# Inverse of image 0 beside the modes of image 1, products folded by matmuls, statistics in SBUF

## What was changed

The inverse of image 0, its additions and its statistics move from the layer 2 block into `modes_phase`. There the products of an image are made per image and brought into the order that the inverse needs by 16 matmuls with a constant matrix of 0, 1 and -1 (`folded`), in place of the trip through DRAM; those of image 0 come ahead of the modes of image 1, those of image 1 within the inverse of image 0. All chunks of image 0 are loaded in one go. The statistics of the images stay in SBUF from block to block. The core of the diff:

```diff
--- before.py
+++ after.py
...
-                sp.wait_ge(grp_ready, n + 2)
-                sp.dma_start(image(stats, n).rearrange("b c s -> (b c) s"), grp_o[0:C, :]).then_inc(grp_stored, 16)
...
-            if second:
-                for q in range(0, 8, 2):
-                    row_spectra(0, 0, q)
-                pe.wait_ge(gs_cleared, 1)
-                pe.wait_ge(gs_ready, 1)
-                for g in range(NGI):
-                    if g == NGI // 2:
-                        pe.wait_ge(gs_cleared, 3)
-                    inverse_bank(0, g)
-                    if g in (2, 4, 6, 8):
-                        row_spectra(0, 1, g - 2)
...
-            if second:
-                for q in range(0, 8, 2):
-                    copy_spectra(0, 0, q)
-                for g in range(NGI):
-                    if by_pool(0, g):
-                        act.wait_ge(y_ready, g + 1)
-                        if g >= 4:
-                            act.wait_ge(y_added_pool, g // 2 - 1)
-                        nc.scalar.activation(moved(g), yps[:, g % 3], ACT.Copy).then_inc(y_moved, 1)
-                    if g in (2, 4, 6, 8):
-                        copy_spectra(0, 1, g - 2)
...
                 dve.wait_ge(ostat, n * HC + 4)
-                dve.wait_ge(grp_stored, n * 16)
                 dve.sem_inc(passed, 1)
-                mean(c, cp, agg_o, ost, grp_o)
+                of = stats[:, max(n - 1, 0)]
+                mean(c, cp, agg_o, ost, of)
                 dve.wait_ge(p2v, cp.next())
-                chained(c, v.tensor_copy(grp_o[:, 1:2], sm[:, 1:2]))
-                dve.sem_inc(grp_ready, 1)
+                chained(c, v.tensor_copy(of[:, 1:2], sm[:, 1:2]))
 
...
-            early = 0 if second else NG
-            input_banks(0, 0, 0, early)
-            prepare(c)
-            input_banks(0, 0, early, NGI)
+            if second:
+                prepare(c)
+                dve.sem_inc(istat, 1)
+            else:
+                input_banks(0, 0, 0, NG)
+                prepare(c)
...
+        fold = sb("fold", [P, 3, FW])
+        moved_rows = sb("moved_rows", [P, 2, GK, W])
+        spectra = [t[:].rearrange("p f c w -> p (f c w)").rearrange("p (h c) -> p h c", c=C) for t in xh]
...
-            for j in range(NCH // 2):
-                load_chunk(sp, src, 0, xa0, xa0_loaded, j)
-            sp.wait_ge(prod_act, 2)
-            sp.wait_ge(prod_dve, 2)
-            for j in range(4):
-                here = slice(C * j, C * j + QUAD * 2 * NB)
-                sp.dma_start(scratch[j], prod[here].rearrange("p n c -> p (n c)")).then_inc(prod_stored, 16)
-            sp.wait_ge(prod_stored, 64)
-            for j in range(4):
-                of = scratch[j].rearrange("p (a m) -> a p m", a=4)
-                to = ordered[4 * j:4 * j + 4].rearrange("a k r b y c -> a (k r b) (y c)")
-                sp.dma_start(to, of).then_inc(ordered_ready, 16)
-            for j in range(NCH // 2, NCH):
+            for j in range(NCH):
...
                 if n:
-                    pe.wait_ge(x4_ready, n)
+                    pe.wait_ge(g_act, 8)
...
+            def products(b):
+                pe.wait_ge(x4_ready, b + 1)
+                if b == 0:
+                    pe.wait_ge(w_dve, 2)
+                    pe.wait_ge(w_act, 2)
+                w = wm[:, W_PAD:W_PAD + W_ALL].rearrange("p (o x y c) -> p x y o c", o=C, x=M, c=2 * QUAD)
+                of = x4[:].rearrange("p n k r b -> p n (k r) b")
+                for a in range(NQ // 4):
+                    for j in range(4):
+                        x, y4 = 4 * j + a // 4, a % 4
+                        ins = nc.tensor.matmul(prod_ps[C * j:C * j + QUAD * 2, a], of[:, 4 * x + y4, :, b],
+                                               w[:, x, y4, :, 0:2], start=True, stop=True)
+                ins.then_inc(prod_ready, 1)
+            def folded(b):
+                pe.wait_ge(prod_cleared, 1)
+                pe.wait_ge(prod_act, 2 * (b + 1) + 2 * b)
+                if b == 0:
+                    pe.wait_ge(prod_dve, 2)
+                rows = prod[:].rearrange("p (a y) (o c) -> p a y o c", a=4, c=2)
+                for t in range(2):
+                    for a in range(4):
+                        for c in range(2):
+                            k = (0, 1)[t] if c == 0 else (2, 0)[t]
+                            ins = nc.tensor.matmul(fold_ps[:, t], fold[:, k, 3 - a:3 - a + P], rows[:, a, :, :, c],
+                                                   start=a == 0 and c == 0, stop=a == 3 and c == 1)
+                ins.then_inc(fold_ready, 1)
+            def row_spectra(half, q0, q1):
+                for q in range(q0, q1):
+                    i = 8 * half + q
+                    if i >= 2:
+                        pe.wait_ge(g_act, i - 1)
+                    if 2 <= i < 10:
+                        pe.wait_ge(g_dve, i - 1)
+                    nc.tensor.matmul(tps[:, 2 + q % 2, 0], tt[0][:, 4 * q:4 * q + 4], eh[:, half * H // 2:(half + 1) * H // 2],
+                                     start=True, stop=True).then_inc(g_ready, 1)
+            def inverse_bank(g):
+                if g % (NGI // 2) == 0:
+                    pe.wait_ge(spectra_cleared, 2 + 2 * (g // (NGI // 2)))
+                    pe.wait_ge(g_act, 8 * (g // (NGI // 2)) + 8)
+                    pe.wait_ge(g_dve, 8)
+                if g >= 4:
+                    if by_pool(g - 4):
+                        pe.wait_ge(y_moved, (g - 4) // 2 + 1)
+                    else:
+                        pe.wait_ge(y_added, (g - 4) // 2 + 1)
+                for r in range(GK):
+                    row = (GK * g + r) * S % (H // 2)
+                    ins = nc.tensor.matmul(cps[:, g % 4, r * W:(r + 1) * W], spectra[g // (NGI // 2)][:, row:row + S], ew[:],
+                                           start=True, stop=True)
+                ins.then_inc(y_ready, 1)
             columns(0, range(4))
             turned(0)
+            row_modes(0)
             columns(1, range(2))
-            row_modes(0)
-            columns(1, range(2, 4))
+            products(0)
+            folded(0)
+            columns(1, range(2, 3))
+            pe.wait_ge(inverse_loaded, 32)
+            pe.wait_ge(tt_act, 2)
+            pe.wait_ge(tt_dve, 2)
+            row_spectra(0, 0, 8)
+            columns(1, range(3, 4))
             turned(1)
-            row_modes(1)
-            pe.wait_ge(x4_ready, NB)
-            pe.wait_ge(w_dve, 2)
-            pe.wait_ge(w_act, 1)
-            w = wm[:, W_PAD:W_PAD + W_ALL].rearrange("p (o x y c) -> p x y o c", o=C, x=M, c=2 * QUAD)
-            for a in range(NQ // 4):
-                for j in range(4):
-                    x, y4 = 4 * j + a // 4, a % 4
-                    ins = nc.tensor.matmul(prod_ps[C * j:C * j + QUAD * 2 * NB, a], x4[:, 4 * x + y4].rearrange("p k r b -> p (k r b)"),
-                                           w[:, x, y4, :, 0:2], start=True, stop=True)
-            ins.then_inc(prod_ready, 1)
             pe.wait_ge(lstm_loaded, 16 * 4)
+            pe.wait_ge(turn_dve, 4)
             nc.tensor.transpose(small[0:C, 0], w2raw[:], ident[:])
             for j in range(2):
                 ins = nc.tensor.transpose(small[0:C, 1 + j], w1raw[:, :, j], ident[:])
             ins.then_inc(lstm_turned, 1)
-        def evacuate(eng, copy, n, mine, col_done, turn_done):
-            for k in range(2):
-                nb = 2 * mine + k
-                eng.wait_ge(col_ready, 4 * n + nb + 1)
-                copy(col[:, nb], cps[:, nb]).then_inc(col_done, 1)
+            row_modes(1)
+            for g in range(NGI):
+                inverse_bank(g)
+                if g in (2, 4, 6, 8):
+                    if g == 2:
+                        pe.wait_ge(lstm_used, 1)
+                    row_spectra(1, g - 2, g)
+                if g == 9:
+                    products(1)
+                if g == 14:
+                    pe.wait_ge(g_act, 16)
+                    folded(1)
...
+        def evacuate_products(eng, copy, b, js, done):
+            eng.wait_ge(prod_ready, b + 1)
+            if b == 0:
+                eng.wait_ge(prod_cleared, 1)
             for j in js:
-                here = slice(C * j, C * j + QUAD * 2 * NB)
+                here = slice(C * j, C * j + QUAD * 2)
                 copy(prod[here], prod_ps[here]).then_inc(done, 1)
+        def unfold(eng, copy, b, ks, done):
+            eng.wait_ge(fold_ready, b + 1)
+            for k in ks:
+                to = tt[b][0:C].rearrange("p o t (y k) -> p k t y o", k=QUAD)[:, k]
+                copy(to, fold_ps[C * k:C * (k + 1)].rearrange("p t (y o) -> p t y o", y=M // QUAD)).then_inc(done, 1)
+        SPLIT = W_ALL * 3 // 4
...
-            evacuate(act, copy, 0, 0, col_act, turn_act)
+            for nb in range(2):
+                evacuate_columns(act, copy, 0, nb, col_act)
+            evacuate_turned(act, copy, 0, 0, turn_act)
             act.wait_ge(w_loaded, 16)
```

(161 more changed lines are left out.)

118 lines of the change are left out of this document (40 added, 78 removed).

## What the kernel has to compute

```python
def _gn(v, G=16, eps=1e-5):          # mean and variance over 2 channels x 256 x 256
    ...
    return ((g - m) / jnp.sqrt(s + eps)).reshape(v.shape)

# layer 0: 3 x 3 convolution with binarised weights
out = lax.conv_general_dilated(x, where(weight > 0, 1., -1.), ...) / DIV
# layer 1: 16 x 16 lowest Fourier modes, mixed over the channels
x_ft = jnp.fft.rfft2(x)
corner = jnp.einsum('bixy,ioxy->boxy', x_ft[:, :, :16, :16], w1c)
return jnp.fft.irfft2(out_ft.at[:, :, :16, :16].set(corner), s=(h, w))
# layer 2: 3 x 3 depthwise convolution, its kernels predicted from the pooled image
hdn = jax.nn.relu(x.mean(axis=(2, 3)) @ w1 + b1)
kernels = (hdn @ w2 + b2).reshape(b, NK, K, K)
# layer 3: row LSTM over skewed columns, 256 steps
```

## Where the time went without the edit

| what | value |
| --- | --- |
| time, median of 3 runs | 1431.84 us (1429.99 to 1433.66) |
| time of the profiled execution | 1426.61 us |
| its span, slowest core (of all 8 cores) | 1424.8 us (1414.6 to 1424.8) |
| TensorE busy | 1039.3 us, 73% |
| VectorE busy | 828.0 us, 58% |
| ScalarE busy | 667.2 us, 47% |
| GpSimd busy | 44.1 us, 3% |
| DMA, both ways | 126.88 MB, mean 89 GB/s |
| first instruction of `modes_phase` | 243.26 us |
| first instruction of the layer 2 block | 343.72 us |
| first instruction of the LSTM block | 649.32 us |

### One profiled run, no edit

One profiled execution on the slowest core, in us unless ns is written; L12 is line 12 of the kernel. 1 busy time (PEld: TensorE's weight loads), 2 busy tenths in 40 slices (PEclk: granted clock), 3 DMA queues, 4 the chain that ended last, 5 costly groups with the idle time before them and its releaser, 6 DMA issues.

```text
span 1424.8 us, 18783 instructions; the slowest of 8 cores (1414.6 to 1424.8 us)
## 1 busy us (share of the span) xinstructions
PE 1039.3 (73%) x6472; PEld 707.7 (50%) x6472; DVE 828.0 (58%) x2632; ACT 667.2 (47%) x1926; POOL 44.1 (3%) x45
## 2 busy tenths in 40 slices
PE   0499996661879899995677666667888777777772
PEld 0233332341644343335666666667777666666661
DVE  4466333354644464333445665666877777887883
ACT  0143342403536633441333333336776776776773
POOL 0000000002420000000000000000000000000000
PEclk9999998665989999997999999999998998999995
DMA  9597594969922224447980303030300300301204
GB/s 195 112 248 190 122 300 91 266 154 160 203 65 61 58 59 97 104 98 135 201 152 1 60 1 60 1 60 1 60 2 1 60 1 11 50 1 25 36 1 59
DMA packets 241310, 126.88 MB, mean 89 GB/s; under 512 B 140128, under 2 KB 240032, under 8 KB 241184
## 3 DMA queue, kind: packets, MB, share of 16 engines
q1 hardware_dynamic: 230352, 119.62, 40.8%
q0 software_dynamic: 1408, 4.49, 1.2%
q10 hardware_dynamic: 9456, 1.57, 0.8%
HBM read 70.56 MB, written 50.59 MB: 85 GB/s over the span
## 4 chain that ended last, share of the span: by engine, by line
DVE 24%; ACT 13%; PE 11%; issue 4%; DMA 2%; SPq 0%; DVEq 0%
PE sums_ls L1226 8%; ACT gate_ls L1249 7%; DVE ig_ls L1326 5%; DVE hid_ls L1339 5%; DVE cell_ls L1329 5%; DVE fc_ls L1323 4%; ACT tc_ls L1261 4%; DVE chunk_ls L1371 2%; DMA img_ls<-x 2%; PE sums_ls L1201 1%; PE sums_ls L1211 1%; ACT hid_ls L1257 1%; DVE chunk_ls L1385 1%; ACT edge_ls L1276 1%; DVE cell_ls L1349 0%
## 5 line engine op out<-in xcount | busy, mean ns | idle before, releaser
L1226 PE MATMUL sums_ls<-hid_ls,wh 128*128 128x128 f32 (+3 forms) x1568 | 280.1, 303 | 197.8 <-ACT hid_ls L1257 104.2
L1226 PEld LDWEIGHTS sums_ls<-hid_ls,wh 128*128 128x128 f32 x1568 | 215.0, 199 | 255.4 <-DVE hid_ls L1339 137.0
L363 PE MATMUL cps_l<-xb_l,wf_l 128*64 128x512 f32 x744 | 334.5, 603 | 0.0
L1249 ACT ACTIVATE gate_ls<-sums_ls,bias 128x128 f32<-128x128 f32 (+27 forms) x784 | 224.7, 332 | 147.7 <-PE sums_ls L1226 140.7
L1201 PE MATMUL sums_ls<-img_ls,wx 128*128 128x128 f32 (+10 forms) x1344 | 213.7, 276 | 3.0 <-DMA img_ls<-x 3.0
L515 ACT ACTIVATE oc_l<-cps_l,nb_l 128x512 f32<-128x512 f32 x128 | 88.0, 687 | 232.9 <-PE cps_l L363 217.7
L1201 PEld LDWEIGHTS sums_ls<-img_ls,wx 128*128 128x128 f32 x1344 | 189.8, 198 | 3.2 <-DMA img_ls<-x 1.8
L1261 ACT ACTIVATE tc_ls<-cell_ls 64x77 f32<-64x77 f32 (+27 forms) x392 | 108.5, 277 | 165.7 <-DVE cell_ls L1329 165.7
L361 PE MATMUL cps_l<-xa,wf_l 128*64 128x512 f32 x384 | 178.8, 613 | 5.6 <-issue 5.1
L1339 DVE SCALAR_TENSOR_TENSOR hid_ls<-gate_ls,tc_ls 64x93 f32<-64x93 f32 (+27 forms) x512 | 120.6, 235 | 90.6 <-ACT tc_ls L1261 87.1
L691 DVE BATCH_NORM_STATS2 ost_l<-oc_l 128x6 f32<-128x512 f32 x128 | 82.1, 683 | 144.9 <-ACT oc_l L515 144.3
(11 more groups left out here) (165 smaller groups left out, 796.5 us busy)
## 6 DMA issues: line engine op xcount, KB each, us to landing
x<-oc_l SPq DMA_DIRECT2D x252, 128.0 KB, 2.4
out_dram<-chunk_ls SPq DMA_DIRECT2D x15, 1024.0 KB, 16.0
img_ls<-x SPq DMA_DIRECT2D x6, 2048.0 KB, 31.3
xa<-in_x_dram SPq DMA_DIRECT2D x32, 256.0 KB, 11.5
xa_l<-in_x_dram SPq DMA_DIRECT2D x32, 256.0 KB, 8.2
xa<-x SPq DMA_DIRECT2D x8, 1024.0 KB, 10.8
xh_md<-x SPq DMA_DIRECT2D x8, 1024.0 KB, 12.6
xa<-x SPq DMA_DIRECT2D x32, 256.0 KB, 10.0
```

Of the source, the lines that this page charges most:

```text
L363: ins = nc.tensor.matmul(cps[2 * C:P, b], wf[u][:, dw], copy_b[:, :, dw:dw + W], **f)
L1226: nc.tensor.matmul(sums[:, c, m % 2, k, 0:width(c, t), tau], tile(wh, k), hid[:, (t - 1) % RING, r0:r0 + width(c, t)], start=False, stop=T ...
L1249: nc.scalar.activation(gate[k][:, r0:r1], sums[:, c, t // BATCH % 2, k, 0:r1 - r0, t % BATCH], ACT.Tanh, bias=bias[:, k:k + 1]).then_inc(g ...
```

## Timing with the edit

Change in run time: -3.0%.

The changed kernel takes 1387.99 us, median of 4 runs (1385.41 to 1392.21), against 1430.91 us (1427.4 to 1433.66) for the kernel before on the same chip: ratio 0.9704, 95% interval 0.9668 to 0.974. That is 42.9 us less, three times the 14 us that were forecast, and outside the range of 1407 to 1430.

A forecast was written before the change was run, and what follows sets the result against it. The prediction took a serial chain seen on VectorE as the bound. Convolution starting at about 403 in place of 411.3 us gave 8 us; with statistics in SBUF the sum was 14 us, so 1418 us, range 1407 to 1430.

The forecast's parts named there:

- 8 us up to layer 2's convolution: Serial chain up to layer 2's convolution: it would start at about 403 us in place of 411.3, 8 us earlier.
- The price of the statistics' trip: Statistics kept in SBUF: saves 2 us each at two block ends and 1.7 us of small loads ahead of layer 3's images.
- The delay of image 1's modes: Modes block: image 0's products, fold and first spectra, put ahead, delay image 1's modes by some 14 us, to 325.
- the first added bank: Image 0's inverse: the first bank is added at about 328 us, 34 us earlier than before.
- The stalls within the inverse: Inverse of image 0: image 1's products and their ScalarE copies stall the adds by about 9 us; it ends near 375.
- The block start: Between the end of the inverse and layer 2's set-up: a block start costing 4 us.
- The set-up: Layer 2 block before the norm: 9 us for constants to land with emptier queues, then 3 us of preparing.
- The loads of image 1 do crowd the first shifted rows: Layer 2, slower case: image 1's loads, beginning only after the inverse, slow the first shifted rows by 6 us more.
- that slower case: Image 1's loads slow set-up to 15 us and first shifted rows by 6 more, inverse stalls double: 1437 us.

## Afterwards

### Why the prediction was wrong

The forecast direction was right; the size was 14 us where the kernel won 42.9. The main cause of the measured outcome is that waits on the serial chain went at three places (the statistics' trip, the modes block, the start of layer 2), together worth three times what the forecast allowed. In ratios to the kernel before: with the statistics in SBUF alone the kernel took 0.988 (17 us); with the products folded and the row modes of image 0 ahead of image 1's columns as well, 0.9781 (another 14 us); with the inverse of image 0 moved as well, 0.9704 (another 11 us). By stretches (means over the 8 cores of one execution of each kernel): the forecast had 8 us up to layer 2's convolution, apart from the statistics, and 20.2 went between the first column matmul and the first convolution matmul; it had 5.7 us for the statistics, and 13.9 went at the two block ends and ahead of the first column matmul; 8.1 went in layer 0, layer 2's convolution and the LSTM, for which it had nothing.

**The price of the statistics' trip was the term that was furthest off.** The prediction took 2 us for the store at each of two block ends and 1.7 us for four small loads, 5.7 us. Keeping the statistics in SBUF and changing nothing else gave 17 us, and putting them back into DRAM in the changed kernel cost 23 us. No run shows the 2 us: from the last statistics to the next block's start passed 5.7 us in place of 0.8, and from those of layer 2 to the first image load of the LSTM 7.0 in place of 0.5. The prediction also left out the load at the start of the modes block, on which TensorE's first matmul waited: 14.81 us idle before it in the kernel before, released by that load. This row was in the profile:

```profile
239.78 0.30 SPq L274 DMA_DIRECT2D stats<-grp_o_l  x1
...
243.26 0.36 SPq L782 DMA_DIRECT2D fh_md<-const_fh_dram  x1
...
244.61 0.43 SPq L785 DMA_DIRECT2D st_md<-stats  x1
...
254.31 1.96 PE L825 MATMUL cps_md<-xa,fh_md 128*32 128x512 f32 x8 [14.81 <-DMA st_md<-stats]
```

The store is issued at 239.78 and the next block starts at 243.26; the load is issued at 244.61 and TensorE starts at 254.31, so 13 us on this core lie in the store and the load of 0.5 KB. Not all of it is theirs, as the constants must land too: with the statistics in SBUF alone TensorE started 7.7 us earlier, counted from the last statistics (mean over the cores). The same loads by DMA issue (KB, us from issue to landing):

```profile
fw_md<-const_fw_dram SPq DMA_DIRECT2D x1, 64.0 KB, 6.9
ident_md<-const_ident_dram SPq DMA_DIRECT2D x1, 64.0 KB, 7.0
...
st_md<-stats SPq DMA_DIRECT2D x1, 0.5 KB, 9.7
```

The Trainium skill, "DMA: Bandwidth & Descriptors", section "Anatomy of one DMA — SWDGE (gpsimd) path", gives a DMA that GpSimd issues a fixed cost of about 2.0 us, most of it the receipt of the write in the target memory. The DMAs here are issued by SyncE, and the small load took 3.7 to 9.7 us from issue to landing over the 8 cores, 6.3 as a mean, so 2 us would have been too low for it.

**The delay of image 1's modes failed too.** The prediction said that the products, the fold and the spectra of image 0 ahead of them would push these modes by 14 us, to 325 us, and the first added bank to 328. They were not pushed: 309.2 us in place of 310.6 by the means, and the first bank was added at 309.1, as its matmuls run while the modes are still scaled. Two things were missed. The whole block starts 8.4 us earlier (235.3 against 243.7) and its first matmul 10.9 us earlier (240.2 against 251.1). And from that matmul to the modes of image 1 the added work costs 9.5 us and not 14, since the row modes of image 0 no longer stand behind columns whose loads have not landed: they start 12.9 us after the first column matmul in place of 25.3, and the products and the fold then fill TensorE's wait for the last loads of image 1. The stretch behind them, from the row modes of image 0 to the modes of image 1, grew by 21.9 us; it holds the added work and two column groups that had stood ahead. The prediction priced the work that is put ahead of image 1's modes and did not ask what had stood ahead of image 0's in TensorE's queue, nor which waits the new work would fill. With that one line put back, the changed kernel lost 19 us (12.2 of them between the first column matmul and the convolution). In the kernels that keep the inverse in the layer 2 block, the fold alone pushed the modes of image 1 back by 13.7 us, nearly the 16 us that the missing trip saved behind them; with the early row modes, by 1.6 us.

**The stalls within the inverse were oversized.** Forecast were 9 us for the products of image 1 and their copies, and measured 4.4 us: 42.2 in place of 37.8. ScalarE does spend about 1.0 us on each of the four copies of image 1's products within the inverse, but the banks now have four buffers in PSUM where they had three, which may be what lets the others run on; that was not tried apart.

**The block start was oversized.** Forecast were 4 us between the inverse and the layer 2 block, measured 0.5 (to VectorE's first instruction in it). In the kernel before 3.3 of the 3.7 us were no cost of a block but the sync queue, still issuing the loads of image 0 that had stood behind the trip of the products; the last work of the block ended at 340.04, the last issue at 343.35:

```profile
339.43 0.61 ACT L920 ACTIVATE tt<-tt 16x512 f32<-16x512 f32 x1
339.82 3.53 SPq L40 DMA_DIRECT2D xa<-x  x3
343.72 3.50 POOL L285 MEMSET gs_l<- 32x4096 f32 x1 [205.46 <-POOLq L711]
```

**The set-up came near in its number, for another reason.** Forecast were 12 us from the block's start to the norm, 9 of them for the constants to land; measured 9.9. But VectorE did not wait for the constants: it was busy clearing its buffers until 361.84, 6.6 us into the block, and began on the landed constants at once. So the 9.9 us are mostly VectorE's own clears and copies:

```profile
361.14 0.70 DVE L569 MEMSET w2r_l<- 128x768 f32 x1
361.87 0.38 DVE L574 COPY w2r_l<-w2raw_l 128x32 f32<-128x32 f32 x3
```

**The loads of image 1 do crowd the first shifted rows.** The prediction named this as a way to a slower kernel and allowed 6 us for it; it shows at 3.3 us: the taps are ready at 376.85 and the first convolution matmul starts at 380.27, where it followed within 0.1 us in the kernel before. The four copies of shifted rows, issued at the same point of the norm, took 10.9 us to land in the changed kernel, among the loads of image 1, and 4.2 before; the second of the changed kernel landed at 380.18 (line of the DMA issues, 365 to 385 us of the changed kernel, then 400 to 415 of the kernel before):

```profile
xb_l<-xa POOLq DMA_DIRECT2D x4, 258.0 KB, 10.9
```

```profile
xb_l<-xa POOLq DMA_DIRECT2D x4, 258.0 KB, 4.2
```

The sum of that slower case was off by a little: 6 us more for the set-up, 6 for the rows and 9 for the stalls on top of 1418 give 1439 and not 1437.

**What stays open.** Some 8 us of the 42 lie in stretches whose own work did not change: 3.5 in layer 0, 2.2 in layer 2's convolution, 2.4 in the LSTM, as means over 8 cores of one execution each. The LSTM took 770 us from its first image load in both kernels with the statistics in DRAM (769.9 and 770.5) and 767 to 768 us in the six others, as means over the cores, so 2 to 3 us of it go with the statistics' loads; how they act there was not followed. Layer 2's convolution took 232.9 to 233.8 us in the three kernels with the inverse of image 0 moved and 235.2 to 237.2 in the five others, so its 2.2 us go with the move; why was not tried. Layer 0 ended its statistics between 234.5 and 238.0 us in the different kernels, so of that part some is the scatter of single executions.

### What to carry to other kernels

A DMA of a few bytes at a block's boundary is priced by the wait that ends with it, on the engine that needs it, and not by its issue time or its bytes: look for the first instruction of the next block and what released it, and then for what else it would still wait for. When work moves on an engine that keeps its order, list what stands ahead of it now and before, with the loads that each of them waits for; here one moved line was worth 12 us. And a change of several parts is not the sum of its parts: the early row modes and the fold each gave nothing that the time shows and 1% together, since the one makes the result early and the other is its only early user.

### What the runs showed of the hardware

The fold is 32 matmul records of 128x128 in either place, but took 5.47 us for image 0 and 3.87 for image 1. The granted clock differs. Busy time and granted clock of both stretches in the changed kernel (stretch, its length, PE busy, weight loads, VectorE, ScalarE, GpSimd, clock, DMA share, GB/s):

```profile
281.40:286.80 5.40, 5.40 (x35) 5.27 (x36) 0.00 (x0) 0.00 (x0) 0.00 (x0) 0.68 1.05 218
332.70:336.50 3.80, 3.80 (x33) 3.80 (x34) 2.04 (x4) 0.95 (x2) 2.33 (x2) 1.00 0.00 0
```

Ahead of the first, TensorE had idled for 2.7 us and before the products for 5.8 us, waiting for VectorE, and the products between the two waits ran at a granted clock of 0.50. The fold begins at 2.4 GHz and falls to 1.2 within it, at 282.8 us, and 0.68 is the mean. The second follows inverse banks that kept it busy and has 2.4 GHz throughout. In the kernel with the fold and the late row modes, where TensorE idled for 9.5 us before the products, the fold from 296.31 to 304.0 took 7.7 us, 6.65 of them busy, at a mean clock of 0.56. So a step on a serial chain can pay twice for the wait ahead of it. The Trainium skill, "TensorE: Matmul & The Clock Gate", section "What's actually happening", says that "the default state is throttled, and activity releases the throttle"; the three stretches here agree, with the lower clock where TensorE had stood.

A load of 0.5 KB in 8-byte pieces, issued behind the constants, landed 6.3 us after its issue as a mean over the cores (3.7 to 9.7). The two loads of 64 KB issued just ahead of it took 4.1 and 4.5 us there, 3.3 and 4.0 with the statistics in SBUF alone, and 2.6 and 2.9 in the changed kernel; on the slowest cores they took 6.9 and 7.0 us before and 2.1 and 2.5 in the changed kernel. Whether the small pieces themselves or the other loads in flight slowed them was not tried apart.
